# One weight transfer per block of a 64-expert layer, and its residual, sum and normalisation done tile by tile behind the gathers

## What was changed

The gate, up and down weights of an expert lie side by side in one input, `in_experts` (64 x 128 x 2.5 KB; 32 of the 128 rows of the down part are zeros), and one transfer of 320 KB brings them into `of_expert`, of which `wgu` and `wd` are now views. The rings go from 6, 4, 6 buffers to 8, 6, 8. In `l3f_combine`, X is added with the first of the eight rows, and the statistics, the `pow`, the normalisation and the store of a tile stand in the same block as the gathers; the call of `layernorm_in` is gone. To have semaphores for this, those of `l2_ffn` are cleared and freed at its end (`k.done_with("l2f_")`).

```diff
@@ -177,7 +177,7 @@
 
     def sem(self, name):
         if name not in self.sems:
-            self.sems[name] = self.ctx.enter_context(self.nc.semaphore(name))
+            self.sems[name] = self.nc.alloc_semaphore(name)
             self.base[name] = 0
         return self.sems[name]
@@ -189,6 +189,13 @@
     def passed(self, name, n):
 
         self.base[name] += n
+
+    def done_with(self, prefix):
+
+        names = [name for name in self.sems if name.startswith(prefix)]
+        self.nc.clear_and_free_semaphores([self.sems.pop(name) for name in names])
+        for name in names:
+            del self.base[name]
 
     def link(self, eng, name, ins):
...
@@ -2338,7 +2346,7 @@
     router = w("router", DC)
     numbers, token, earlier = w("numbers"), w("token"), w("earlier")
     F16 = mybir.dt.float16
-    x_ring, w_ring, y_ring = 6, 4, 6
+    x_ring, w_ring, y_ring = 8, 6, 8
     with ExitStack() as ctx:
         sb = lambda name, shape, dt=F32: k.sb(ctx, "l3f_" + name, shape, dt)
...
@@ -2358,7 +2366,9 @@
         token_ids = sb("token_ids", [P, P], I32)
         weight = sb("weight", [P, TILES, chosen])
         rows, xT = sb("rows", [P, x_ring, D]), sb("xT", [P, 3, DC, P])
-        wgu, wd = sb("wgu", [P, w_ring, DC, 2 * inter]), sb("wd", [P, w_ring, D])
+        of_expert = sb("of_expert", [P, w_ring, DC * 2 * inter + D])
+        wgu = of_expert[:, :, :DC * 2 * inter].rearrange("p n (c f) -> p n c f", c=DC)
+        wd = of_expert[:, :, DC * 2 * inter:]
         silu, h = sb("silu", [P, 2, P]), sb("h", [P, 2, P])
         y_out, y = sb("y_out", [P, y_ring, D]), sb("y", [P, TILES, D])
@@ -2499,9 +2509,7 @@
                     e = sp.value_load(experts_row[0:1, b:b + 1], min_val=0, max_val=experts - 1)
                     if b >= w_ring:
                         sp.wait_ge(down_done, b - w_ring + 1)
-                    sp.dma_start(wgu[:, b % w_ring, :, :].rearrange("p c f -> p (c f)"),
-                                 k.expert_gu[e]).then_inc(loaded[b % w_ring], 16)
-                    sp.dma_start(wd[:inter, b % w_ring, :], k.expert_down[e]).then_inc(loaded[b % w_ring], 16)
+                    sp.dma_start(of_expert[:, b % w_ring, :], k.experts[e]).then_inc(loaded[b % w_ring], 16)
                     if b >= w_ring:
                         store(b - w_ring)
...
@@ -2519,7 +2527,7 @@
                     last.then_inc(x_turned, 1)
 
                 def gates(b):
-                    pe.wait_ge(loaded[b % w_ring], 32 * (b // w_ring + 1))
+                    pe.wait_ge(loaded[b % w_ring], 16 * (b // w_ring + 1))
                     pe.wait_ge(x_copied, b + 1)
                     if b >= 2:
@@ -2606,9 +2614,16 @@
                     elif b >= 20 and b % 10 == 0 and b // 10 - 2 < TILES:
                         weights_by_place(b // 10 - 2)
 
+        names = ("summed", "stats", "combined", "variance", "rstd", "normed")
+        summed, stats_done, combined, var_ready, rstd_ready, normed = (k.sem("l3f_out_" + n) for n in names)
         with nc.Block("l3f_combine") as block_:
             @block_.gpsimd
             def _(pool):
+                def rstd(i):
+                    pool.wait_ge(var_ready, i + 1)
+                    nc.gpsimd.tensor_tensor(k.rstd[:, i:i + 1], k.var[:, i:i + 1], k.minus_half[:, :],
+                                            ALU.pow).then_inc(rstd_ready, 1)
+
                 for n in range(y_ring):
                     pool.wait_ge(y_stored[n], 16 * len(range(n, blocks, y_ring)))
@@ -2618,34 +2633,63 @@
                         rows[:, j % x_ring, :], None, k.moe_out,
                         bass.IndirectOffsetOnAxis(place_ids[:, j // chosen, j % chosen:j % chosen + 1], 0)
                     ).then_inc(gathered[j % x_ring], 16)
+                    if j % chosen == chosen - 1 and j >= 2 * chosen:
+                        rstd(j // chosen - 2)
+                rstd(TILES - 2)
+                rstd(TILES - 1)
 
             @block_.vector
             def _(dve):
-                for j in range(TILES * chosen):
+                def add_row(j):
                     i, n = divmod(j, chosen)
-                    before = len(range(j % x_ring, blocks, x_ring))
-                    dve.wait_ge(gathered[j % x_ring], 16 * (before + j // x_ring + 1))
-                    if n == 0:
-                        ins = nc.vector.tensor_scalar(y[:, i, :], rows[:, j % x_ring, :], weight[:, i, n:n + 1], None,
-                                                      ALU.mult)
-                    else:
+                    earlier_gathers = len(range(j % x_ring, blocks, x_ring))
+                    dve.wait_ge(gathered[j % x_ring], 16 * (earlier_gathers + j // x_ring + 1))
+                    if n:
                         dve.wait_ge(weighed, j)
-                        ins = nc.vector.scalar_tensor_tensor(y[:, i, :], rows[:, j % x_ring, :], weight[:, i, n:n + 1],
-                                                             y[:, i, :], ALU.mult, ALU.add)
-                    ins.then_inc(weighed, 1)
-
-        layernorm_in(k, "l3f_out",
-                     lambda i, bank: [(bank[:, :D], k.identity[:, :], y[:, i, :], True, True, False)])
+                    nc.vector.scalar_tensor_tensor(y[:, i, :], rows[:, j % x_ring, :], weight[:, i, n:n + 1],
+                                                   (y if n else k.X)[:, i, :], ALU.mult, ALU.add).then_inc(weighed, 1)
+
+                def spread_of(i):
+                    dve.wait_ge(weighed, chosen * (i + 1))
+                    nc.vector.bn_stats(k.stats[:, i % 2, :], y[:, i, :]).then_inc(stats_done, 1)
+                    dve.wait_ge(stats_done, i + 1)
+                    nc.vector.bn_aggr(k.mv[:, i, :], k.stats[:, i % 2, :]).then_inc(combined, 1)
+                    dve.wait_ge(combined, i + 1)
+                    nc.vector.tensor_scalar(k.var[:, i:i + 1], k.mv[:, i, 1:2], 1e-5, None, ALU.add).then_inc(var_ready, 1)
+
+                def norm(i):
+                    dve.wait_ge(rstd_ready, i + 1)
+                    nc.vector.tensor_scalar(k.X[:, i, :], y[:, i, :], k.mv[:, i, 0:1], k.rstd[:, i:i + 1],
+                                            ALU.subtract, ALU.mult).then_inc(normed, 1)
+
+                for i in range(TILES):
+                    for n in range(chosen):
+                        add_row(chosen * i + n)
+                        if n == 1 and i:
+                            spread_of(i - 1)
+                        if n == 2 and i >= 3:
+                            norm(i - 3)
+                norm(TILES - 3)
+                spread_of(TILES - 1)
+                norm(TILES - 2)
+                norm(TILES - 1)
+
+            @block_.sync
+            def _(sp):
+                for i in range(TILES):
+                    sp.wait_ge(normed, i + 1)
+                    sp.dma_start(k.store[i], k.X[:, i, :]).then_inc(k.sem("stored"), 16)
+                sp.wait_ge(k.sem("stored"), 16 * TILES)
 
 
...
@@ -2725,8 +2769,9 @@
               "in_tokens": np.broadcast_to(a["itok_BxS_13_99985"].reshape(1, T), (P, T))}
 
     gu = np.stack([a["L3_ffn_w_gate"], a["L3_ffn_w_up"]]).reshape(2, 64, DC, P, 96)
-    arrays["in_expert_gu"] = gu.transpose(1, 3, 2, 0, 4).reshape(64, P, DC * 2 * 96)
-    arrays["in_expert_down"] = a["L3_ffn_w_down"]
+    down = np.zeros((64, P, D), np.float32)
+    down[:, :96] = a["L3_ffn_w_down"]
+    arrays["in_experts"] = np.concatenate([gu.transpose(1, 3, 2, 0, 4).reshape(64, P, DC * 2 * 96), down], 2)
     layouts = {}
     for stage in STAGES:
```

More of the change, by code:

```diff
@@ L2328, in l2_ffn @@
         layernorm_in(k, "l2f_out", out_products)
+    k.done_with("l2f_")
 def l3_ffn(k, w):
@@ L2642, with decoder @@
              8: l2_ffn, 9: l3_attn, 10: l3_xattn, 11: l3_ffn}
-def decoder(nc, layouts, x, ctxT, consts, tokens, packs, expert_gu, expert_down, out):
+def decoder(nc, layouts, x, ctxT, consts, tokens, packs, experts, out):
     with ExitStack() as ctx:
         k = Core(nc, ctx)
-        k.expert_gu, k.expert_down = expert_gu, expert_down
+        k.experts = experts
         k.moe_rows = nc.dram_tensor("moe_rows", (T, D), F32, kind="Internal").ap()
@@ L2740 @@
             ins["in_tokens"], {stage: ins[f"in_pack{stage}"] for stage in STAGES if layouts[stage]},
-            ins["in_expert_gu"], ins["in_expert_down"], out)
+            ins["in_experts"], out)
     r = _run(nc, [arrays], core_ids=[0])
```

## The computation

```python
logits = x @ gate_weight.T
scores = softmax(logits)
topk_w, topk_idx = top_k(scores, 8)
topk_w = topk_w / sum(topk_w)
...                                    # rows sorted by expert
out = ragged_dot(silu(ragged_dot(rows, w_gate)) * ragged_dot(rows, w_up), w_down)
y = sum over the 8 chosen of out * topk_w
...
x = _layernorm(x + y)                  # the output
```

## Baseline

| | us |
|---|---|
| median of 3 runs | 2060.39 (2055.47 to 2103.13) |
| profiled execution | 2057.04 |
| its span | 2055.1 |
| last stage from its first expert load to the end | 1650.3 to 2055.1 |

### Its profile

The page is one execution under the profiler, slowest core; times in us unless marked ns, Lnnn a source line. Parts: engine busy times, 40 slices in busy tenths (PEclk is TensorE's granted clock), DMA queues, the critical chain, the costliest instruction groups (busy, mean ns, idle before and its releaser), DMA issues. The chain is left out here.

```text
span 2055.1 us, 26481 instructions
## 1 busy us (share of the span) xinstructions
PE 1543.0 (75%) x8449; PEld 929.4 (45%) x8451; DVE 1180.9 (57%) x2280; ACT 840.2 (41%) x1646; POOL 551.3 (27%) x577
## 2 busy tenths in 40 slices
PE   6899689884474677786999978998979567777701
PEld 4656436553231222263444453355655456665601
DVE  3547642346753999969999944443654633332234
ACT  2247421214534665517999922113642222322200
POOL 0100300102110999940000010111024044443275
PEclk9999789996787899997555579997999689999955
DMA  2100000011000000011333310000000067888832
GB/s 81 58 9 2 1 21 0 24 54 47 1 28 0 0 1 1 1 73 26 73 73 73 73 47 0 0 0 1 2 2 14 21 202 235 253 243 241 206 101 88
DMA packets 132041, 122.06 MB, mean 59 GB/s; under 512 B 77121, under 2 KB 124129, under 8 KB 130497
## 3 DMA queue, kind: packets, MB, share of 16 engines
q1 hardware_dynamic: 122736, 95.33, 16.2%
q0 software_dynamic: 9168, 25.05, 4.8%
HBM read 84.81 MB, written 18.74 MB: 50 GB/s over the span
## 5 line engine op out<-in xcount | busy, mean ns | idle before, releaser
L2528 PE MATMUL psum<-l3f_xT,l3f_wgu 128*96 128x128 f32 x1016 | 145.4, 288 | 65.8 <-DMA l3f_wd<-in_expert_down 65.4
L1631 POOL TENSOR_TENSOR l_drive<-l_area,l_xpad 128x512 f32<-128x512 f32 x128 | 158.3, 1270 | 88.6 <-ACT l_xpad L1649 88.6
L2488 POOL DMA_INDIRECT l3f_rows<-moe_rows,l3f_token_ids x127 | 120.2, 947 | 210.9 <-PE psum L2517 161.5
L347 ACT ACTIVATE XT<-psum 128x256 f32<-128x256 f32 x96 | 36.8, 383 | 338.9 <-PE psum L368 338.9
L2575 DVE COPY l3f_xT<-psum 128x256 f32<-128x256 f32 x127 | 53.9, 425 | 203.4 <-PE psum L2517 203.1
L428 POOL TENSOR_TENSOR rstd<-var,minus_half 128x1 f32<-128x1 f32 x104 | 66.2, 636 | 383.1 <-DVE var L399 383.1
L1605 PE MATMUL psum<-l_drive,consts 128*128 128x512 f32 x256 | 136.2, 636 | 37.7 <-DVE l_drive L1696 37.7
L2528 PEld LDWEIGHTS psum<-l3f_xT,l3f_wgu 128*96 128x96 f32 x1016 | 120.6, 169 | 88.3 <-DMA l3f_wd<-in_expert_down 87.7
L2024 ACT ACTIVATE l2x_rings<-psum,l2x_mx,l2x_q_s 128x1024 f32<-128x1024 f32 x128 | 154.1, 1204 | 8.6 <-DVE l2x_mx L1995 6.5
L1981 DVE TENSOR_REDUCE l2x_mx<-psum 128x1 f32<-128x1024 f32 x128 | 155.1, 1212 | 0.9 <-PE psum L1947 0.9
L1690 DVE TENSOR_TENSOR_SCAN l_state<-psum,l_drive 128x512 f32<-128x512 f32 x128 | 151.7, 1204 | 5.2 <-ACT psum L1662 4.5
(11 more groups left out here) (471 smaller groups left out, 3354.1 us busy)
## 6 DMA issues: line engine op xcount, KB each, us to landing
l3f_wgu<-in_expert_gu SPq DMA_DIRECT2D x127, 192.0 KB, 3.2
moe_out<-l3f_y_out SPq DMA_DIRECT2D x127, 128.0 KB, 3.9
l3f_wd<-in_expert_down SPq DMA_DIRECT2D x127, 96.0 KB, 4.0
arena<-in_pack SPq DMA_DIRECT2D x1, 3660.0 KB, 12.4
arena<-in_pack SPq DMA_DIRECT2D x1, 3277.0 KB, 10.8
arena<-in_pack SPq DMA_DIRECT2D x1, 2688.0 KB, 9.9
arena<-in_pack SPq DMA_DIRECT2D x1, 2303.0 KB, 8.4
l3f_rows<-moe_rows,l3f_token_ids POOLq DMA_INDIRECT x127, 4.4
```

What stands on the lines that cost most here:

```text
L1631: nc.gpsimd.tensor_tensor(drive[:, (4 * i + c) % 8, :], dx[:, c, half * HALF:(half + 1) * HALF], b_copy[:, i % 2, :], ALU.mult).then_inc(d ...
L2488: nc.gpsimd.indirect_dma_start(rows[:, b % x_ring, :], None, k.moe_rows, bass.IndirectOffsetOnAxis(token_ids[:, b:b + 1], 0)).then_inc(gat ...
L2528: last = nc.tensor.matmul(k.bank(2 + b % 2)[:inter, n * P:(n + 1) * P], wgu[:, b % w_ring, c, n * inter:(n + 1) * inter], xT[:, b % 3, c, ...
```

## Timing with the edit

The edit saved 2.7% of the run time.

The changed kernel took **2002.95 us** (median of 4 runs, 1994.60 to 2008.73) against 2058.18 for the kernel before on the same chip (4 runs, 2055.47 to 2103.13): ratio **0.9733, 95% interval 0.9684 to 0.9782**. The forecast was 2002 us. The profiled execution took 2008.73 us, with a span of 2006.9.

A forecast was written before the change was run, and what follows sets the result against it. SyncE's issuing (2.07 us a block) was taken as the loop's floor, with DMA work deciding afterwards. Terms -38 - 8 + 4.0 - 13.1 + 0.3 = -54.8 took the profiled 2057.0 us to 2002, range 1972 to 2042.

The forecast's parts named there:

- The first part: First 99 blocks of the last layer's loop: 191 us against 229, 38 less.
- the DMA work decide: First 99 blocks: 1.79 us of DMA work each at a 0.95 share sets the pace, 1.88 us a block.
- The term for the packet: Loop's loads: a line through two measured packet sizes gives 116 ns per 2.5 KB packet, 0.93 us a block, 0.10 less.
- the first rival: Loop: TensorE becomes the bound, first 99 blocks at 1.63 us each, 63 us less, 1977 in all; chance 0.17.
- I price this in the 0.95 alone: Deeper rings in the loop: credited only through the DMA engines' share rising from 0.90 to 0.95.
- The late part: Last 28 blocks of the loop, slots all reading row 0: 66 us against 74, 8 less.
- The combine: Gathers that combine rows: five `pow` on GpSimd before the last gather add 4.0 us; other added work is hidden.
- The tail: From the last add to the end: 4.5 us instead of 17.6, 13.1 less.
- The semaphore clear: One more GpSimd instruction between two layers: 0.3 us, put between nothing and 0.65.
- Packet size brings nothing: Loop: loads take 1.14 us a block, first part 15 us less, late 2 less, 2031 in all; chance 0.14.
- transfer-bound: Loop: transfers were the limit all along at 240 GB/s, added zeros cost 18 us more, 2066 in all; chance 0.10.
- The DMA share above 0.9: Loop: a DMA share of 0.9 or more was named as a sign that the forecast is right.

The follow-up runs named there:

- fat: The changed kernel with 0.5 KB of zeros added to each of a load's 128 rows (3 KB packets): 2017.39 us, 0.9770 of the kernel before.
- thin: The changed kernel with the down weights left out of loads from the seventh block on (1.5 KB packets): 1995.63 us, 0.9669 of the kernel before.
- one_load: The changed kernel with the old rings (6, 4, 6) and old combine, keeping only the single transfer: 2061.41 us, 0.9981 of the kernel before.
- two_queues: The kernel before, both transfers and old rings kept, with ScalarE issuing the down-weight load instead of SyncE: 2060.99 us, 0.9981.
- rings_only: The kernel before with rings of 8, 6, 8 and the semaphores cleared for them, nothing else: 2049.02 us, 0.9920.
- spread: The changed kernel with each empty slot p naming row p instead of row 0: 1978.42 us, 0.9578 of the kernel before.
- combine_only: The kernel before with the new combine, on the old rings: 2054.34 us, 0.9943.
- drain: The changed kernel with the last two inverse roots moved from GpSimd to ScalarE (root) and VectorE (reciprocal): 1995.28 us, 0.9670 of the kernel before.

## Review

### Why the prediction was right, point by point

**The total** of -54.8 us met -54.4 in the traces, because three errors cancelled: 8.7 too little in the first part, 6.2 too much late, 2.9 too much at the end. That the sum came so close is luck.

**The first part: -46.7 instead of -38.** The step that failed is the one that had the DMA work decide, 1.88 us a block. The term for the packet held: between 1700 and 1800 us q1 works 0.739 x 100 / 57.5 blocks = 1.285 us a block, less 0.39 for the store 0.90, 112 ns a packet against 116. The same sum gives 128 ns for fat's 3 KB and 79 for thin's 1.5, where the forecast's line gives 134 and 81. But after's waits and fat's bytes show that this time isn't the bound. The blocks go at TensorE's 1.63, the pace of the first rival, which came out at 166 us for this part: to that come eight steps of 1.1 us behind `weights_by_place` and one of 1.3 behind `normalise` (10), the start (the first two blocks take 3.6 more) and two blocks at the end of the stretch that already wait for late loads (5). 161 + 10 + 4 + 5 = 180; measured 181.3. It was a mixture: the rival's mechanism, a time half-way. The signs say the same: SyncE's cycle came at 1.56 us, but the median step from load to load in this part is 1.63, not 1.9, and SyncE waits 27.4 us for buffers, not far longer than 22.

**"I price this in the 0.95 alone"** was the wrong reason of the rings. They are a condition of the whole gain: one_load has the forecast's removed issue and no gain. I had read SyncE's 22.2 us of waiting for buffers as slack. It was small only because the issue cycle of 2.07 stood nearly as high as the ring's turn (9.3 / 4 = 2.33 with one load), so that each hid the other. By the Trainium skill ("DMA: Bandwidth & Descriptors", Issuing engines are not separate DMA queues), spreading the issue over engines saves only sequencer time, usually small; two_queues agrees as it stands, at 0.9981. rings_only at 0.9920 against the whole loop's change shows the limit of that sentence: with buffers enough, the one load is worth the difference of 216.4 and 181.3 us. How much of that is SyncE's 0.5 us and how much the fewer and larger packets isn't shown, since no run has two loads on two queues with six weight buffers.

**The late part: -1.8 instead of -8.** The pace was right, 64.4 / 27 = 2.39 against 2.36. The base was wrong: I cut at the loads, which run blocks ahead of the work, and took 74 us for 28 blocks; 27 blocks by their `silu` took 66.2. The reason given, slots that all read row 0, is shown by spread.

**The combine: +3.7 against +4.0.** Five `pow` between the gathers cost 0.74 us each. The adds, statistics and stores stayed hidden, as forecast: VectorE still stood still 0.76 us for its gather before the last add. combine_only, with the old loop, has the same 82.5 us.

**The tail: -10.2 instead of -13.1.** The chain was right (drain goes from the last add at 2013.87 to the end at 2018.1, 4.2 us against 4.5); the drain of GpSimd, which the list of waits names under another engine, was missed.

**The semaphore clear** was put at 0.3 us. From the last `pow` of the layer before it to the first product of the next are 2.04 us in before and 2.29 in after, and to GpSimd's first instruction 2.00 and 2.54: the size was right.

**The rivals.** "Packet size brings nothing" (214 us for the first part) and "transfer-bound" (18 us more in the loop) fall with the 181.3 us measured; in fat a fifth more bytes cost 4.8. The DMA share above 0.9, which the forecast named as its sign, came true for a reason that doesn't bear it out.

### What to carry to other kernels

Before an issue or a transfer is removed from a loop with a ring of buffers, work out the ring's own turn (landing, plus the time from first use to release, over its depth): a queue that hardly waits may just stand level with it, and then only both edits together pay. A DMA share of 1.00 is settled by changing the bytes and by what the busiest engine waits for, not by reading it. In a padded gather, let the empty slots name different rows (some 29 us here), and look at what the engine that issued gathers does last in its stage (3.1 us here).

### What the runs showed of the hardware that was not expected

- GpSimd's DRAIN at the end of the combine, in which it issued 64 gathers, ends 5.3 us after its last instruction: 2006.7 against 2001.40 in after, 2017.5 against 2012.19 in drain. In blocks of before in which it issues none, the DRAIN is short, and the last of them ends 0.1 us after the last `pow` of the earlier trace rows:

```profile
L351 POOLq DRAIN  x13: 747/751/764, 92.0 to 2051.8; - x13
```

  At the end of the loop, which has gathers too, it ends 3.8 us after the last one's issue in before (1941.9 against 1938.15) and 9.7 in after (1897.1 against 1887.49), so that 5.3 is the combine's figure and no general one; why isn't shown. The other engines wait for it at the barrier, and the list of waits names TensorE.
- Gathers of 128 slots that mostly name one row: 282 ns a packet against 134 for different rows (after and spread, 1840 to 1875 us), and loads on the other queue land in 8.5 us instead of 4.7.
- At a DMA share of 1.00 and 340 GB/s (after, 1700 to 1800 us), a fifth more load bytes cost 0.04 us in a block of 1.73 and moved at 371 GB/s (fat).
